# Routed convolution on one core: 3-tap rows mixed raw and transformed in PSUM, in place of a pass over all weights

## What was changed

- `prologue` is gone. The first group's four images are loaded, and their statistics and gates are taken from them. The statistics of each later group are taken by ScalarE from images staged in `xs` during two phases ahead, its gates during the phase before its first mixing.
- The stored taps a, b, c themselves are mixed (18 chunks for one half, not 24). In the first two mixings they come from the input and are split on the way, in the order a, c, b, and the pairs are stored to `wpair` for the later groups. VectorE makes the two transformed rows from the mixed taps in PSUM.
- A mixing follows every fifth convolution step (`GAP`), 18 in 96 steps.
- The residual bias is no longer added to the image in `routed_conv`; it is worked into the statistics and the last bias of the second layer. The moments of the output are taken by ScalarE with `accum_out`, not by VectorE.

```diff
-KCH = U // GS
+NCH = 3 * CC * 3
+GAP = 5
+TAP_AT = (0, 2, 1)
+STAGE_FIRST = (8, 11, 14, 17)
+STAGE_LOAD = (1, 5, 9, 13)
+STAGE_USE = (8, 24, 44, 64)
-WR = 3
+WR = 4
...
-        prologue(nc, xv, route, wmix, consts, cols, wpair, cst, col, gavg, eps, rs, nb, bdh, bdl)
-        routed_conv(nc, xv, wpair, x1s, col, rs, nb, bdh, bdl, mv1)
+        routed_conv(nc, xv, route, wmix, consts, cols, wpair, x1s, cst, col, mv1)
...
# the queue of SyncE
+            for r in range(2, NCH + 2):
+                load_raw(r)
+                store_pair(r - 2)
+                if r in STAGE_FIRST:
+                    load_half(-1, 1, STAGE_FIRST.index(r))
...
# ScalarE
+            def raw_high(r):
+                act.wait_ge(raw_in[r % 2], 16 * (r // 2 + 1))
+                need(act, p_out[r % 2], 16 * (r // 2))
+                need(act, mixed, r - 1)
+                act.activation(wr[:, 2 * (r % 2) + 1, 0], raw(r), ACT.Copy, scale=WS).then_inc(hi_ok, 1)
+            def taps_high(g, H, m):
+                cd, pos = divmod(m, 3)
+                bank, _ = place(g, H, m)
+                act.wait_ge(mixed, 2 * NCH * g + NCH * H + m + 1)
+                last = act.activation(wdh[:, H, PH * cd + 3 * pos], pm[bank][:, :].rearrange("p (b m) -> p b m", b=GS),
+                                      ACT.Copy, scale=1.0 / GSC)
+                if pos == 0:
+                    last = act.activation(sm[:, :], pm[bank][:, :], ACT.Copy)
+                last.then_inc(mix_hi, 1)
+            def moments(dst, src, sync):
+                step(act.activation(jk[:, :], src, ACT.Copy, scale=1.0 / N, accum_out=dst[:, 0:1]))
+                step(act.activation(jk[:, :], src, ACT.Square, scale=1.0 / IMG, accum_out=dst[:, 1:2]))
+                act.nop().then_inc(sync, 1)
...
# VectorE
+            def taps_low(g, H, m):
+                cd, pos = divmod(m, 3)
+                bank, times = place(g, H, m)
+                second = pm[place(g, H, 3 * cd + 1)[0]]
+                if pos < 2:
+                    dve.wait_ge(mix_hi, PH * group(g, H, cd) + pos + 1)
+                    dve.scalar_tensor_tensor(wdl[:, H, PH * cd + 3 * pos], pm[bank][:, :].rearrange("p (b m) -> p b m", b=GS),
+                                             1.0 / GSC, wdh[:, H, PH * cd + 3 * pos], ALU.mult, ALU.subtract).then_inc(mix_lo, 1)
+                if pos == 1:
+                    step(dve.tensor_tensor(sm[:, :], sm[:, :], second[:, :], ALU.add))
+                if pos == 2:
+                    dve.wait_ge(mixed, 2 * NCH * g + NCH * H + m + 1)
+                    dve.tensor_tensor(second[:, :], sm[:, :], pm[bank][:, :], ALU.subtract)
+                    dve.tensor_tensor(pm[bank][:, :], sm[:, :], pm[bank][:, :], ALU.add).then_inc(
+                        m_free[place(g, H, 3 * cd)[0]], 1)
+            def sums_low(g, H, cd):
+                for n, (k, m) in enumerate(((1, 3 * cd + 2), (2, 3 * cd + 1))):
+                    bank, _ = place(g, H, m)
+                    dve.wait_ge(mix_hi, PH * group(g, H, cd) + n + 3)
+                    dve.scalar_tensor_tensor(wdl[:, H, PH * cd + k], pm[bank][:, :].rearrange("p (b m) -> p b m", b=GS),
+                                             0.5 / GSC, wdh[:, H, PH * cd + k], ALU.mult, ALU.subtract).then_inc(m_free[bank], 1)
...
# TensorE, in a phase
+                        m, rest = divmod(at, GAP)
+                        if to and rest == GAP - 1 and m < NCH:
+                            mix(*to, m)
```

More of the change, by code:

```diff
@@ new lines, in routed_conv @@
+        mask = sb("mask", [P, JB])
+        bg = sb("bg", [P, 2, GS * JB], F16)
+        bn = xs[:, 0:GS * CC * 12].rearrange("p (k h a) -> p k h a", h=2, a=6)
+        st = sb("st", [P, GS * CC, 2])
+        mt = sb("mt", [P, GS * CC, 2])
+        mg = sb("mg", [P, GS * CC, 2])
+        tm, t2, sd, rs, nb = [sb(n, [P, GS * CC]) for n in ("tm", "t2", "sd", "rs", "nb")]
+        se = sb("se", [P, GS, CC])
+        gate = sb("gate", [P, GS])
+        hb = sb("hb", [P, 1])
+        pm = [ctx.enter_context(nc.psum_tensor(f"pm{k}", [P, 512], F32)) for k in range(4)]
@@ new lines, in routed_conv, with phases @@
+        block = ctx.enter_context(nc.Block())
+        def phases(eng, phase, chain=None, per=0):
+            for H in range(2):
+                phase(0, H)
+            with eng.Fori(1, NG - 2) as g:
+                if chain:
+                    chain.loop(g - 1, per)
+                for H in range(2):
+                    phase(g, H)
+            if chain:
+                chain.end(NG - 3)
+            for g in (NG - 2, NG - 1):
+                for H in range(2):
+                    phase(g, H)
@@ new lines, in at_most, with mixes, ready, previous @@
+        def at_most(g, n):
+            return not isinstance(g, int) or g < n
+        def mixes(g, H):
+            return (g + H, 1 - H) if at_most(g, NG - 1) or not H else None
+        def ready(g, H, i):
+            if not H and i < 2:
+                return g, i + 2
+            if H and i >= 2 and at_most(g, NG - 1):
+                return g + 1, i - 2
+            return None
+        def previous(g, H, i):
+            if i:
+                return g, H, i - 1
+            if H:
+                return g, 0, GS - 1
+            return None if isinstance(g, int) and g == 0 else (g - 1, 1, GS - 1)
@@ L174, in _, with job, place, group @@
+        def job(g, H, i):
+            return PH * (2 * GS * g + GS * H + i)
+        def place(g, H, m):
+            n = NCH * H + m
+            return n % 4, 2 * NCH // 4 * g + n // 4
+        def group(g, H, cd):
+            return CC * 3 * (2 * g + H) + cd
+        def raw(r):
+            return wr[:, 2 * (r % 2)].rearrange("p k f -> p (k f)").bitcast(F32)
+        def image(s):
+            return xv[s] if isinstance(s, int) else xv[bass.ds(s, 1)].rearrange("a p c n -> (a p) c n")
         @block.sync
@@ L187, in _ @@
[L187 to L204, removed]
@@ new lines, in _, with phase @@
+            for r in range(2, NCH + 2):
[3 more added lines that the diff above has]
+                    load_half(-1, 1, STAGE_FIRST.index(r))
+            def phase(g, H):
+                to = mixes(g, H)
+                for m in range(NCH):
+                    if isinstance(g, int) and g == 0 and not H:
+                        if NCH + m + 2 < 2 * NCH:
+                            load_raw(NCH + m + 2)
+                        store_pair(NCH + m)
+                    elif to:
+                        load_w(*to, m)
+                    if m in STAGE_LOAD and at_most(g, NG - 2 if H else NG - 1):
+                        load_half(g, H, STAGE_LOAD.index(m))
@@ L375, in _ @@
+            phases(sp, phase)
             for i in range(GS):
@@ L417, in _, with phase @@
-            for i in range(GS):
-                load_x(0, i)
-            for i in range(2):
-                low(0, i)
-            slots(pool, slot)
+                    low(0, i, c)
+            def phase(g, H):
+                for i in range(GS):
+                    done = previous(g, H, i)
+                    if done:
+                        store(*done)
+                        if done[1] and at_most(done[0], NG - 1):
+                            load_x(done[0] + 1, done[2])
+                    x = ready(g, H, i)
+                    if x:
+                        for c in range(CC):
+                            low(*x, c)
@@ L423, in _, with step @@
+            phases(pool, phase)
+            store(NG - 1, 1, GS - 1)
         @block.scalar
         def _(act):
-            def normal(g, i):
+            chain = Tally(a_step)
+            def step(ins):
+                chain.inc(ins)
+                act.wait_ge(a_step, chain.value())
+            def raw_high(r):
[3 more added lines that the diff above has]
+                act.activation(wr[:, 2 * (r % 2) + 1, 0], raw(r), ACT.Copy, scale=WS).then_inc(hi_ok, 1)
@@ L463, in slot @@
-            def slot(g, H, i, last, mixes, ready):
-                if H and i == 0 and not last:
-                    gates(g + 1)
-                for n, m in enumerate(mixes):
-                    if m:
-                        mix(*m)
-                    if ready and n == 0:
-                        normal(*ready)
-                    if ready and n == 1:
-                        high(*ready, 0)
-                    if ready and n == 2:
-                        biased(*ready)
-                    if ready and n == 5:
-                        high(*ready, 1)
@@ new lines, in gates @@
+            def gates(g):
+                act.wait_ge(gate_pe, g + 1)
+                act.activation(gate[:, :], pgate, ACT.Tanh, scale=0.5, bias=hb[:, :]).then_inc(gate_ok, 1)
+            for r in range(2):
+                raw_high(r)
+            root(0)
+            gates(0)
+            for m in range(NCH):
+                raw_high(m + 2)
+                if m % 3 < 2:
+                    taps_high(0, 0, m)
+                else:
+                    sums_high(0, 0, m // 3)
```

(192 more changed lines are left out.)

469 lines of the change are left out of this document (147 added, 322 removed).

## What the kernel has to compute

```python
B, C_IN, H, W = (32, 256, 28, 28); NUM, C_OUT, K = (8, 256, 3)
se = inputs.reshape(b, c, -1).mean(axis=-1)              # inputs = _gn(x): 32 groups of 8 channels
gates = jax.nn.sigmoid(se @ route_w.T + route_b)
w_dyn = (gates @ weight.T).reshape(b, C_OUT, c, K, K)    # one kernel per image
out = jax.vmap(conv_one)(inputs, w_dyn)                  # 3x3, stride 1, pad 1
x = x + out + bias.reshape(1, -1, 1, 1)
...                                                      # layer 1: x = x + linear attention(_gn(x))
```

## The kernel as it stood

| what | value |
|---|---|
| median of three runs | 2815.76 us (2814.16 to 2819.58) |
| profiled execution, its time | 2814.73 us |
| profiled execution, its span | 2813.2 us |
| mean granted TensorE clock | 0.965 |
| TensorE matmul busy | 2412.2 us (86%), 21392 instructions |
| VectorE busy | 1602.8 us (57%) |
| ScalarE busy | 1323.9 us (47%) |
| GpSimd busy | 299.2 us (11%) |
| HBM read, written | 459.15 MB, 177.64 MB |

### Profiler output for the unedited kernel

How to read it: one execution, slowest core, us unless ns; L and a number is a source line. 1 busy time by engine, 2 the same in 40 slices (tenths; PEclk the granted TensorE clock), 3 DMA queues, 4 the chain that set the end, 5 groups by cost and what they waited for, 6 DMA issues and landing times. The chain is left out here.

```text
span 2813.2 us, 54957 instructions
## 1 busy us (share of the span) xinstructions
PE 2412.2 (86%) x21392; PEld 1635.7 (58%) x21392; DVE 1602.8 (57%) x2851; ACT 1323.9 (47%) x2312; POOL 299.2 (11%) x188
## 2 busy tenths in 40 slices
PE   0028999999999999999699999967886999999998
PEld 0016666666666666665366666657884555555555
DVE  8955565646464656564677777721112555555555
ACT  3225252424252424240577777721114666666664
POOL 2323130303030303030000000000000000000000
PEclk9998999999999999999899999988998999999999
DMA  9976666666666666661565665579994545454553
GB/s 391 418 312 225 231 237 233 228 230 217 231 222 230 225 236 220 233 226 67 180 205 198 202 203 195 195 272 373 374 343 169 195 171 197 163 195 168 188 181 112
DMA packets 277427, 639.34 MB, mean 227 GB/s; under 512 B 14737, under 2 KB 162705, under 8 KB 276113
## 3 DMA queue, kind: packets, MB, share of 16 engines
q1 hardware_dynamic: 261200, 560.29, 57.6%
q0 software_dynamic: 16064, 76.55, 7.0%
HBM read 459.15 MB, written 177.64 MB: 226 GB/s over the span
## 5 line engine op out<-in xcount | busy, mean ns | idle before, releaser
L605 PE MATMUL pc<-xh,wdh 128*128 128x392 f16 x1536 | 512.2, 333 | 49.8 <-DVE wdl L507 28.8
L605 PE MATMUL pc<-xh,wdl 128*128 128x392 f16 x1536 | 511.8, 333 | 1.0 <-issue 1.0
L605 PE MATMUL pc<-xl,wdh 128*128 128x392 f16 x1536 | 512.5, 334 | 0.0
L507 DVE SCALAR_TENSOR_TENSOR wdl<-pm,wdh 128x512 f16<-128x512 f32 x384 | 264.9, 690 | 402.9 <-ACT wdh L453 395.4
L453 ACT ACTIVATE wdh<-pm 128x512 f16<-128x512 f32 x384 | 227.3, 594 | 564.9 <-PE pm L592 564.9
L592 PEld LDWEIGHTS pm<-bg,wr 128*128 128x128 f16 x9216 | 332.2, 100 | 86.1 <-DMA wr<-wpair 22.6
L592 PE MATMUL pm<-bg,wr 128*128 128x64 f16 x9216 | 345.0, 196 | 29.6 <-DMA wr<-wpair 28.9
L1059 PE MATMUL pq<-dq,tz 128*128 128x224 f32 x1024 | 210.8, 371 | 59.4 <-issue 37.0
L520 DVE SCALAR_TENSOR_TENSOR xg<-pc,xg 128x392 f32<-128x392 f32 x384 | 203.9, 559 | 77.3 <-PE pc L605 77.2
L1059 PEld LDWEIGHTS pq<-dq,tz 128*128 128x128 f32 x1024 | 205.4, 202 | 64.8 <-issue 39.3
L605 PEld LDWEIGHTS pc<-xh,wdh 128*128 128x128 f16 x1536 | 150.9, 98 | 136.2 <-issue 51.8
(11 more groups left out here) (143 smaller groups left out, 3602.1 us busy)
## 6 DMA issues: line engine op xcount, KB each, us to landing
wr<-wpair SPq DMA_DIRECT2D x384, 512.0 KB, 4.2
vd<-dt SPq DMA_DIRECT2D x32, 1024.0 KB, 6.1
tz<-gd SPq DMA_DIRECT2D x16, 2048.0 KB, 19.7
dq<-vd SPq DMA_DIRECT2D x8, 4096.0 KB, 25.8
od<-ot SPq DMA_DIRECT2D x8, 3584.0 KB, 22.1
hq<-hd SPq DMA_DIRECT2D x32, 896.0 KB, 5.8
wt<-od SPq DMA_DIRECT2D x32, 896.0 KB, 4.7
xs<-in_x SPq DMA_DIRECT2D x32, 784.0 KB, 23.1
```

The source lines that it names most:

```text
L507: dve.scalar_tensor_tensor(wdl[:, H, :, u, :], pm[u % 4][:, :].rearrange("p (b m) -> p b m", b=GS), 1.0 / GSC, wdh[:, H, :, u, :], ALU.mul ...
L605: last = pe.matmul(pc[k][:, 0:NT], wk[:, H, i, u, :], xk[:, i, c, k, dy:dy + IMG, :], start=(c == dy == 0 and wk is wdh and xk is xh), sto ...
```

## On the chip

The kernel now needs 6.4% less time.

The changed kernel takes 2635.64 us (median of 4 runs, 2633.43 to 2639.1), the kernel before 2815.03 us beside it: a ratio of 0.9361, 95% interval 0.9345 to 0.9377. That is 179 us less; the two profiled spans differ by 181.3 us.

A forecast was written before the change was run, and what follows sets the result against it. The prediction took TensorE to set the end of the routed convolution. Savings of 63 and 122 us, less 12 and 22 us of waits, made 151 us, so 2665 us, 8 times in 10 between 2615 and 2725.

The forecast's parts named there:

- Step 1: Routed convolution: six of 24 mixings a phase go from TensorE's path, 4.2 us a phase, 63 us over 15 phases.
- Step 2: Head: without the pass over all weights, convolution starts near 118 us, not about 240 us; 122 us saved.
- Step 3: First phase: VectorE also splits 16 taps of the second half, 19 us; TensorE waits some 12 us.
- Step 4: All phases: bunched transforms on VectorE make TensorE wait 1.5 us a phase, 22 us in all added.
- Step 5: Statistics of later groups, taken ahead: they stay off the path, at no cost in time.
- The rival: All phases: VectorE and ScalarE wait for each other through four banks, over 80 us a phase, 2850 us; chance of slower 0.04.

The follow-up runs named there:

- the reordered kernel: The changed kernel, with ScalarE issuing the high part of the next raw tap ahead of an image's high part, eight times; 2619.36 us, ratio 0.9305.

## Looking back

### Why the prediction was right in its sum, and where its steps missed

The forecast was 2665 us (2615 to 2725), reached as 63 us for fewer mixings, 122 us for an earlier start, less 12 us in the first phase and 22 us of new waits. Measured were 2635.64 us, 179 us saved in place of 151.

**Main cause.** The time came from TensorE's waiting, more than from its work. Of 181.3 us between the two profiled spans, 129.9 us are the earlier first convolution (111.0 us in place of 240.9 us) and 83.4 us are 14 full phases of 63.8 us in place of 69.8 us; 38.9 us were given back in the first phase. The earlier start is mainly the pass over the weights: the kernel before with that pass left out started 89.8 us earlier and took 92 us less. The other 40 us (four images' statistics ahead in place of 32, 18 mixings in place of 24) were not taken apart. The phases gained in ways that run into each other. With the matmuls put back into the changed kernel it took 31 us more, not 59; its 14 phases still took 57 us less than before at the same number of matmuls. In the kernel before, fewer matmuls alone gave 49 us (43 us in the 14 phases), and a finer wait at the phase border alone 33 us (26 us there). A third part no run took alone: TensorE pauses where the loop over the groups turns, six times and about 30 us in all before, four times and 8.4 us in all in the changed kernel, whose first and last groups are written out.

For the 14 phases this can be laid out in us. "Full pace" is 14 times 64.8 or 60.6 us, from the 0.167 us of a convolution matmul and the 0.70 us of a mixing; "idle" is the window less TensorE's busy time; the remainder is mostly the slow clock (granted in the same order: 0.97, 0.98, 0.97, 0.99 and 1.00).

| kernel | length | full pace | idle | remainder |
|---|---|---|---|---|
| before | 976.7 | 907.2 | 49.6 | 19.9 |
| before, finer border wait | 950.7 | 907.2 | 31.5 | 12.0 |
| before, fewer matmuls | 933.3 | 848.4 | 63.2 | 21.7 |
| changed | 893.3 | 848.4 | 34.5 | 10.4 |
| changed, matmuls put back | 919.6 | 907.2 | 11.5 | 0.9 |

**Step 1, six mixings fewer a phase, 4.2 us each phase: right as work.** The change from full pace 907.2 to 848.4 us is that step, 58.8 us over 14 phases, and a mixing still takes 0.70 us. As time it was less: 43 us of the 14 phases with the cut alone in the kernel before, and 26 us when it was taken back out of the changed kernel.

**Step 2, convolution starts near 118 us: nearly right, by two errors that partly cancel.** The gates were ready at 26 us, not 40; the 18 taps took 4.7 us each (85 us), not 4.3. In the head the order of ScalarE's queue was at fault: with the tap's high part moved ahead of the image's, the start came down to 97.9 us.

**Step 3, TensorE waits some 12 us in the first phase: this failed.** The phase took 106.3 us, 39 us longer than before, where the forecast's 12 us, its 1.5 us of waiting in every phase and the saved mixings together meant 9 us longer. The forecast priced the split as work for VectorE (19 us of it), and set that against free time. Cut to an eighth of its columns, the split gave back 7.5 us only. TensorE was idle for 29.5 us of the 106 and had a granted clock of 0.86 over all of it: 60.6 at full pace, 29.5 idle and about 0.14 x 106 = 15 us for the clock make 105. The long waits were paid twice, as two stretches of 4 us in the first phase show, one of standing still and one that ends it at half the clock (in the 4 us behind them the clock is still 0.79):

```profile
168.00:172.00 4.00, 0.10 (x1) 0.00 (x0) 2.43 (x2) 2.22 (x3) 2.96 (x1) 0.86 0.53 212
172.00:176.00 4.00, 1.57 (x26) 1.43 (x27) 3.80 (x6) 3.27 (x7) 0.56 (x1) 0.50 0.46 103
```

What the forecast left out are the waits from queue to queue. The largest is for the sums by which VectorE frees a bank, 16.8 us in four waits, and the longest of these (6.83 us) goes back to ScalarE standing 4.08 us for an image staged for the statistics.

**Step 4, 1.5 us of new waits a phase, nothing taken off: the sign of the sum was wrong.** New waits came, for VectorE's sums and evictions: 13.3 us over the 14 phases, 0.95 us a phase. But the forecast took the old waits as staying ("the rest is clock and a pause"), and they fell by more: the wait for the last split at the borders within a group and behind the loop, 17.5 us, went altogether, and the pauses at the loop's turns went from about 30 to 8.4 us. (The profile puts two of the turns down to the split, and so has 25.4 and 22.0 us.) Idle time fell by 15.1 us and the remainder by 9.5 us, where 21 us of growth were in the sum. That is a miss of 46 us in the 14 phases.

**Step 5, statistics ahead stay off the path: missed.** In the 14 phases TensorE waited six times, 12.5 us in all and 2.1 us at most, for ScalarE's moments ahead of the statistics matmul. In the first phase it waited 4.7 us for them, and they stand in the chain of its longest wait.

**The sum.** The forecast was 28 us short of what was saved. The first phase took 30 us more than forecast, the 14 phases gave 46 us more, the start 8 us more, and the last phase and the other stages 7 us that were not in the sum (these are of the profiled executions, whose difference is 181 us). That the total lay well within the range is in good part luck: two misses larger than the one that remained went opposite ways.

The rival (VectorE and ScalarE, waiting for each other through the four banks, hold each phase at over 80 us) fits one phase: the first, at 106.3 us. In the 14 others VectorE was busy for 75% of the time and its waits stayed short.

### What to carry to other kernels

- Before pricing a cut in work on the bound engine, list its waits in that stage: a change that also moves the last producer away from a border can gain more than the work, and a cut alone leaves that wait standing (43 us of 59 in the 14 phases, idle time up by 14 us).
- A wait of a few microseconds on TensorE can cost itself and then a stretch at the lower clock. Here that followed ten of 14 pauses of 2.0 to 5.5 us in the kernel before, and three of 30 waits in the changed one.
- Count the turns of a hardware loop among the waits: each cost 3.7 to 5.5 us in the kernel before.
- In a start-up chain across four queues, look for what stands ahead of the critical instruction in its own queue, before counting busy time: an eighth of the split gave 10 us, another order of it 16 us.

### What the runs showed of the hardware

- Granted clock. After a pause of 5.49 us at a turn of the loop TensorE came back at 0.50 in a stretch of 2 us (the lower level, 1.2 of 2.4 GHz), and after ten of 14 pauses of 2.0 to 5.5 us the clock fell and was at 1.00 again at most 8 us behind the return. Length alone does not decide it: of seven pauses of 2.0 us it followed four, and a pause of 3.5 us in the changed kernel had none. With 48 us more matmul time in it and 11.5 us of idle time in 919, the loop of the changed kernel showed 1.00 throughout. The Trainium skill, "TensorE: Matmul & The Clock Gate", section "What's actually happening", says that a gate sets the clock to one of these two levels by how busy TensorE has been recently. The traces agree: after the pause of 5.49 us three stretches of 2 us have 0.50, 0.66 and 1.00, the middle one holding the change.
- VectorE beside GpSimd. The split with two SBUF inputs took 1.21 to 1.23 us alone and 3.13 us when GpSimd's subtraction of 2.96 us had begun 0.9 us before; it ended 1.07 us after that one (75.11 and 74.04 us). The Trainium skill, "SBUF — State Buffer", section "Who interferes with whom", says that such an instruction contends with a GpSimd one that reads SBUF, and that the shared ports are an exclusive lock. The trace agrees: the split ended about its own length behind the subtraction. In the reordered kernel all 34 splits took 1.20 to 1.32 us.
- A turn of the loop on TensorE, mostly with nothing seen that it waits for, was a pause of 3.7 to 5.5 us in the kernel before and of 1.4 to 3.5 us in the changed one. The number of matmuls in the loop does not explain it: with 1440 in it (fewer matmuls alone, kernel before) the pauses were 5.5 to 6.3 us, and with 1728 (put back into the changed kernel) 1.3 to 1.9 us. The DMA queue that loads instructions moved blocks of 0.02 MB, most of them some 10 us apart; at each of the ten turns of the two kernels it moved two, 3 us apart, the second as TensorE came back (937 and 940 us for the return at 939.9 us before, 788 and 791 us for that at 790.9 us in the changed kernel). So a wait for code is a candidate; no run tested it.
